# A scanned oscillator network with a gated unit behind it: the unit's products regrouped between the network's stages

### What does this kernel compute?

```python
def derivative(q, p, drive):                       # network, 256 units, batch 32
    i_couple = tanh(q) @ coupling.T
    dq = q - q**3 / 3 - p + drive + i_couple + bias
    dp = 0.08 * (q + 0.7 - 0.8 * p)
# four such stages (Runge-Kutta) make a step: q, p -> clip(q_next), clip(p_next)
x = x + q_trace
def cell(h, x):                                    # gated unit, one call per step
    gi = x @ W_ih + b_ih                           # i_r, i_z, i_n
    gh = h @ W_hh + b_hh                           # h_r, h_z, h_n
    r, z = sigmoid(i_r + h_r), sigmoid(i_z + h_z)
    n = tanh(i_n + r * h_n)
    return (1 - z) * n + z * h
x = x + h_trace
x = x + sample(x, grid=cond)
x = x + attend_and_normalise(x)
```

### Which lines change?

The bias product becomes four products of 32 columns each. Whole groups replace halves: input group 0 moves from stages two and three to stage three, input group 1 from three and four to four, and both recurrent groups go behind the coupling of stage four (one half group stood before it). ScalarE reads the gates ahead of showing p to PSUM, and the update gate's copy comes after that. The bias parts are made in a tile of their own from the first stage on and are copied over at the end of the first step. The warm-up has 95 products in place of 92.

```diff
                 if n == 0:
-                    act.wait_ge(coupled, 2)
+                    act.wait_ge(staged, 1)
                     act.wait_ge(ld_bias, 16)
-                    nc.scalar.copy(bmov[0:8, :], bsrc[:, :]).then_inc(part_ready, 1)
-                else:
+                    nc.scalar.copy(bstg[0:8, :], bsrc[:, :]).then_inc(part_ready, 1)
+                elif n == 1:
                     act.wait_ge(rest_ready, 1)
                     nc.scalar.copy(bprt[:, :], bres[:, :]).then_inc(part_ready, 1)
-                    nc.scalar.copy(bmov[32:40, :], bres[:, :]).then_inc(bias_act, 1)
+                    nc.scalar.copy(bstg[32:40, :], bres[:, :]).then_inc(part_ready, 1)
+                else:
+                    act.wait_ge(part_ready, 3)
+                    act.wait_ge(bias_ready, 1)
+                    act.wait_ge(coupled, 2)
+                    nc.scalar.copy(bmov[0:72, :], bstg[0:72, :]).then_inc(bias_act, 1)
+                    act.wait_ge(ld_kb, 16)
+                    nc.scalar.copy(bselb[:, :], bselw[:, :]).then_inc(bias_act, 1)
...
                     if s == 1:
+                        if unit:
+                            gate_rz(t - 2)
                         if network:
                             show_p(t)
                         if unit:
-                            gate_rz(t - 2)
-                    if t == 0 and s == 3:
-                        bias_part(0)
-                    if t == 0 and s == 4:
-                        bias_part(1)
-
-                        act.wait_ge(ld_kb, 16)
-                        nc.scalar.copy(bselb[:, :], bselw[:, :]).then_inc(bias_act, 1)
+                            gate_z(t - 2)
+                    if t == 0 and s != 2:
+                        bias_part((0, 1, 2)[s // 2])
...
             def gate_bias():
 
-                nc.tensor.matmul(gates[:, 0:N], bselb[:, :], bmov[:, :], start=True, stop=False, skip_group_check=True)
+                for j in range(J):
+                    nc.tensor.matmul(gates[32 * j:32 * j + 32, 0:N], bselb[:, 32 * j:32 * j + 32], bmov[:, :], start=True, stop=False,
+                                     skip_group_check=True)
...
                 gate_bias()
-                pe.wait_ge(x1_ready, t + 1)
-                pe.wait_ge(ld_ih[0], 16)
-                gate_x(0, 0, 2)
 
                 pe.wait_ge(t_ready, t * 4 + 2)
                 couple(2)
...
                 inject(3, 2, q2[:, :], False)
-                gate_x(0, 2, 4)
-                pe.wait_ge(ld_ih[1], 16)
-                gate_x(1, 0, 2)
+                pe.wait_ge(x1_ready, t + 1)
+                pe.wait_ge(ld_ih[0], 16)
+                gate_x(0)
 
                 pe.wait_ge(t_ready, t * 4 + 3)
                 couple(3)
...
                 inject(4, 3, q3[:, :], False)
-                gate_x(1, 2, 4)
+                pe.wait_ge(ld_ih[1], 16)
+                gate_x(1)
+
+                pe.wait_ge(t_ready, t * 4 + 4)
+                couple(4)
                 pe.wait_ge(hT_ready, t + 1)
                 pe.wait_ge(ld_hh, 32)
-                gate_h(0, 0, 2)
-
-                pe.wait_ge(t_ready, t * 4 + 4)
-                couple(4)
-                gate_h(0, 2, 4)
-                gate_h(1, 0, 4)
+                gate_h(0)
+                gate_h(1)
...
-            for _ in range(92):
+            for _ in range(95):
...
                 if t == 0:
 
-                    bias_rest(bsrc[:, :], 1, bres[:, :], rest_ready)
                     pool.wait_ge(rest_ready, 1)
                     pool.wait_ge(grid_ready, 1)
-                    bias_rest(bres[:, :], 2, bmov[64:72, :], bias_ready)
+                    bias_rest(bres[:, :], 2, bstg[64:72, :], bias_ready)
...
             z34(0)
+            bias_rest(bsrc[:, :], 1, bres[:, :], rest_ready)
```

More of the change, by code:

```diff
@@ L141, in build @@
         bmov = sb("bmov", [P, N], BF16)
+        bstg = sb("bstg", [P, N], BF16)
         x1 = sb("x1", [P, W])
@@ L221, in build @@
             sem("rn_ready"), sem("pre_ready"), sem("un_ready"), sem("hB_ready"), sem("hT_ready"))
-        first_act, xh_ready = sem("first_act"), sem("xh_ready")
+        first_act, xh_ready, staged = sem("first_act"), sem("xh_ready"), sem("staged")
         middle_act = sem("middle_act")
@@ L377, in gate_rz, with gate_z @@
                                      ACT.Tanh, scale=0.5).then_inc(rz_ready, 1)
+            def gate_z(u):
                 act.wait_ge(rz_ready, u + 3)
@@ L562, in gate_bias, with gate_x, gate_h @@
             def gate_bias():
-                nc.tensor.matmul(gates[:, 0:N], bselb[:, :], bmov[:, :], start=True, stop=False, skip_group_check=True)
-            def gate_x(r, first, last):
-                for j in range(first, last):
+                for j in range(J):
+                    nc.tensor.matmul(gates[32 * j:32 * j + 32, 0:N], bselb[:, 32 * j:32 * j + 32], bmov[:, :], start=True, stop=False,
+                                     skip_group_check=True)
+            def gate_x(r):
+                for j in range(J):
                     nc.tensor.matmul(gates[32 * j:32 * j + 32, 0:192], x1[:, 32 * r:32 * r + 32],
                                      wih[:, r, j, :], start=False, stop=False, skip_group_check=True)
-            def gate_h(r, first, last):
-                for j in range(first, last):
+            def gate_h(r):
+                for j in range(J):
                     ins = nc.tensor.matmul(gates[32 * j:32 * j + 32, 64:256], hT[:, 32 * r:32 * r + 32],
@@ L593, in step @@
                 pe.wait_ge(clipped, 2 * t + 2)
-                pe.wait_ge(onto_ready, 2)
                 inject(2, 0, z[:, 1, :], True)
@@ L617, in step @@
                 pe.wait_ge(q_kept, t * 4 + 2)
-                pe.wait_ge(onto_ready, 4)
+                pe.wait_ge(onto_ready, 3)
                 inject(4, 0, z[:, 3, :], True)
@@ L638, in last_products @@
                 pe.wait_ge(x1_ready, T + 1)
-                gate_x(0, 0, 4)
-                gate_x(1, 0, 4)
+                gate_x(0)
+                gate_x(1)
                 pe.wait_ge(hT_ready, T + 1)
-                gate_h(0, 0, 4)
-                gate_h(1, 0, 4)
+                gate_h(0)
+                gate_h(1)
             pe.wait_ge(zeroed, 1)
-            for _ in range(92):
+            for _ in range(95):
                 nc.tensor.matmul(p_gru[1][0:32, 0:32], bmov[:, 0:32], bmov[:, 0:32], start=True, stop=True, skip_group_check=True)
@@ L746, in _ @@
             nc.gpsimd.memset(bmov[:, :], 0.0).then_inc(zeroed, 1)
+            nc.gpsimd.memset(bstg[:, :], 0.0).then_inc(staged, 1)
             nc.gpsimd.memset(score[:, :, :], 0.0).then_inc(zeroed, 1)
@@ L762, in bias_rest @@
                 pool.wait_ge(part_ready, part)
-                nc.gpsimd.tensor_tensor(out_ap, source, (bmov[0:8, :], bprt[:, :])[part - 1], ALU.subtract).then_inc(signal, 1)
+                nc.gpsimd.tensor_tensor(out_ap, source, (bstg[0:8, :], bprt[:, :])[part - 1], ALU.subtract).then_inc(signal, 1)
             def z1(t):
@@ L984, in next_q @@
                 if t == 0 and s == 1:
-                    dve.wait_ge(onto_ready, 3)
+                    dve.wait_ge(onto_ready, 2)
                 nc.vector.scalar_tensor_tensor(out=q_psum, in0=bank[s], scalar=RATE[s], in1=other[:, :], op0=ALU.mult,
@@ L1083, in _ @@
             dve.wait_ge(ld_kon, 16)
-            scaled_identity(0).then_inc(onto_ready, 1)
-            cubic(0, 1)
-            for n in range(1, 3):
+            for n in range(3):
                 ins = scaled_identity(n)
             ins.then_inc(onto_ready, 1)
+            cubic(0, 1)
             for n in range(3, 6):
```

### What did one profiled run look like?

The page is one execution under the profiler, slowest core; times in us unless marked ns, Lnnn a source line. Parts: engine busy times, 40 slices in busy tenths (PEclk is TensorE's granted clock), DMA queues, the critical chain, the costliest instruction groups (busy, mean ns, idle before and its releaser), DMA issues.

```text
span 187.1 us, 19035 instructions
## 1 busy us (share of the span) xinstructions
PE 173.6 (93%) x8061; PEld 134.5 (72%) x8061; DVE 144.0 (77%) x783; ACT 143.8 (77%) x652; POOL 131.8 (70%) x345
## 2 busy tenths in 40 slices
PE   7779999999999999999999999999999997997920
PEld 6557777777777777777787777777777775655810
DVE  1657888888888888888888888888888883515894
ACT  4437788888888888888888888888888888634620
POOL 3454668888888888888888888787677773373293
PEclk9999999999999999999999999999999999999996
DMA  5824005110020002000300030005500000000006
GB/s 137 306 83 153 18 16 196 38 76 0 4 88 25 2 2 102 11 0 2 106 6 2 2 114 0 2 0 160 176 4 2 0 2 4 0 4 0 0 0 224
DMA packets 5366, 9.66 MB, mean 52 GB/s; under 512 B 1112, under 2 KB 3168, under 8 KB 5344
## 3 DMA queue, kind: packets, MB, share of 16 engines
q1 hardware_dynamic: 4336, 8.76, 13.7%
q10 hardware_dynamic: 1008, 0.68, 1.2%
HBM read 8.36 MB, written 1.08 MB: 50 GB/s over the span
## 4 chain that ended last, share of the span: by engine, by line
PE 82%; DVE 6%; issue 3%; DMA 3%; POOL 2%; ACT 1%; SPq 1%; DVEq 0%; POOLq 0%
PE p_x L549 22%; PE p_x L557 21%; PE p_gru L575 15%; PE p_gru L569 13%; PE p_x L672 4%; PE p_gru L564 3%; DMA wih<-in_w_ih_dram 3%; PE p_x L584 1%; DVE p_x L1176 1%; PE p_gru L699 1%; DVE st L1162 1%; PE p_x L684 1%; PE p_l L692 0%; DVE mv L1168 0%; DVE p_x L986 0%
## 5 line engine op out<-in xcount | busy, mean ns | idle before, releaser
L557 PE MATMUL p_x<-t_full,coup 128*32 128x32 f32 x4096 | 63.7, 199 | 0.0
L557 PEld LDWEIGHTS p_x<-t_full,coup 128*32 128x32 f32 x4096 | 49.8, 111 | 16.8 <-ACT t_full L402 14.7
L569 PE MATMUL p_gru<-wih,x 128*32 128x192 f32 x528 | 51.3, 329 | 1.6 <-issue 1.0
L575 PE MATMUL p_gru<-whh,hT 128*32 128x192 f32 x528 | 44.2, 330 | 0.5 <-DVE hT L1037 0.5
L402 ACT ACTIVATE t_full<-p_x 128x64 f32<-128x64 f32 x127 | 28.5, 224 | 20.3 <-DVE p_x L986 16.3
L549 PE MATMUL p_x<-z,onto 128*32 128x64 f32 x1024 | 42.3, 228 | 0.5 <-POOL z L767 0.5
L549 PE MATMUL p_x<-q,onto 128*32 128x64 f32 x1536 | 42.0, 219 | 0.0
L352 ACT ACTIVATE dist<-ixb,kon 128x256 f32<-128x256 f32 x64 | 31.8, 500 | 0.1
L549 PEld LDWEIGHTS p_x<-q,onto 128*32 128x32 f32 x1536 | 31.5, 110 | 0.0
L986 DVE SCALAR_TENSOR_TENSOR p_x<-p_x,g 128x64 f32<-128x64 f32 x96 | 21.9, 228 | 10.0 <-PE p_x L557 7.2
L549 PEld LDWEIGHTS p_x<-z,onto 128*32 128x32 f32 x1024 | 24.3, 108 | 6.3 <-POOL z L767 2.9
(11 more groups left out here) (122 smaller groups left out, 313.0 us busy)
## 6 DMA issues: line engine op xcount, KB each, us to landing
ixb<-grid_scratch SPq DMA_DIRECT2D x8, 512.0 KB, 3.5
wih<-in_w_ih_dram SPq DMA_DIRECT2D x2, 384.0 KB, 5.1
whh<-in_w_hh_dram SPq DMA_DIRECT2D x2, 384.0 KB, 3.8
out_dram<-drv SPq DMA_DIRECT2D x4, 128.0 KB, 1.8
out_dram<-drv ACTq DMA_DIRECT2D x4, 128.0 KB, 1.9
xT<-in_x_dram SPq DMA_DIRECT2D x1, 448.0 KB, 3.9
coup<-in_coup_t_dram SPq DMA_DIRECT2D x1, 256.0 KB, 3.3
xT<-in_x_dram SPq DMA_DIRECT2D x1, 256.0 KB, 3.0
```

Of the source, the lines that this page charges most:

```text
L557: ins = nc.tensor.matmul(bank[s][32 * j:32 * j + 32, 32 * rnn:32 * rnn + 32], coup[:, rm, P * rnn + 32 * j:P * rnn + 32 * j + 32], t_full[ ...
L569: nc.tensor.matmul(gates[32 * j:32 * j + 32, 0:192], x1[:, 32 * r:32 * r + 32], wih[:, r, j, :], start=False, stop=False, skip_group_check ...
L575: ins = nc.tensor.matmul(gates[32 * j:32 * j + 32, 64:256], hT[:, 32 * r:32 * r + 32], whh[:, r, j, :], start=False, stop=(r == R - 1), sk ...
```

### What were the times without the change?

| | before |
|---|---|
| time, median of 3 (us) | 189.24 (189.0 to 189.81) |
| the profiled execution's time (us) | 189.0 |
| its span (us) | 187.1 |
| TensorE matmul busy | 173.6 us, 93% |
| VectorE busy | 144.0 us, 77% |
| ScalarE busy | 143.8 us, 77% |
| GpSimd busy | 131.8 us, 70% |
| granted TensorE clock, mean | 0.991 |
| input products L569 | x528, 329 ns each |
| recurrent products L575 | x528, 330 ns each |
| coupling L557 | x4096, 199 ns each |

### Faster or slower?

Run time went down by 1.5%.

| | before | after |
|---|---|---|
| time, median of 4 (us) | 189.33 (189.0 to 189.81) | 186.57 (186.19 to 186.69) |
| ratio after/before, 95% interval | | 0.9849 (0.9823 to 0.9875) |
| span of the profiled execution (us) | 187.1 | 184.7 |

What follows compares the result with a forecast made beforehand. It took stage two's coupling as delayed, and the unit's own chain (VectorE's transpose before stage three's next state) as bounding steps with table work: 189.2 - 1.0 (loop) - 0.5 (early bias) = 187.7 us, between 185.8 and 189.1 us.

Steps and rivals of the forecast that it cites:

- stage two's coupling should end 0.11 us earlier: Loop, stage two: with four bias tiles draining in time, the coupling ends 0.11 us earlier, against 0.57 us before.
- why it was late: Stage two's coupling takes 0.57 us because a bias product and half an input group stand directly before it; stage three's 0.46.
- the recurrent products hardly grow: Behind stage four: recurrent products grow from 12 to 16 instructions, but their 0.84 us should hardly grow.
- The slower case: Sixteen recurrent products end about 0.1 us later, delaying gates and transpose: 2.4 us over 24 steps, about 190.4 us; slower: 0.08.
- 0.1 us in seven steps, at most 0.02 us in 24: Loop: about seven steps without GpSimd table work gain 0.1 us; some 24 with it, 0.02 at most; 1.0 us.
- early bias, 0.5 us: Start: GpSimd's bias remainder (0.67 us) stands before step one's first table; made early, it gives back 0.5 us.

### Why was the prediction right, and what it missed?

The change saved 2.8 us (186.57 against 189.33 us, ratio 0.9849, interval 0.9823 to 0.9875). The main cause of that outcome is in the start, which brought 1.60 of the 2.43 us by which the changed kernel leads at its last step: about 0.8 us because a standstill of TensorE in the first step ended at 9.17 us in place of 9.94, 0.62 us by the early bias, and 0.2 us by step one's shorter stage. The loop brought 0.83 us. The prediction was 187.7 us, between 185.8 and 189.1 us; it held the time and the direction, and its likeliest time was 1.1 us too long. The two terms that it added up, 1.0 us for the loop and 0.5 us for the bias, measured 0.83 and 0.62 us, so its sum was right for its own reasons. The standstill came on top; that this too was a gain, and not a loss, was luck.

- **Step: "stage two's coupling should end 0.11 us earlier".** Right. The coupling takes 0.46 us in place of 0.57 us, and the stage 1.08 in place of 1.19 us in every undisturbed step.
- **Step: why it was late.** The prediction named a bias product and half an input group together, and that was the cause: each without the other did no harm. With the old order of products and four bias tiles the stage took 1.08 us; with four tiles as the only edit of the old kernel also 1.08 us; and with one wide bias and no half group 1.08 us as well. With the four tiles as the only edit, steps 2 to 30 fell from 132.21 to 131.25 us, so the loop would have gained as much without the regrouping. Behind a wide bias the half group began 0.34 us after the step's first state, behind tiles 0.18 us. The Trainium skill, TensorEngine Tiling (Array Packing), section Tiling Modes, says that tiles work independently and that a change of the tiling mode drains the engine; the 0.22 us from the wide bias to the half group against 0.12 us from the tiled bias agree with it, though no run here tells a drain from plain occupation of the four tiles.
- **Step: the recurrent products hardly grow.** Right: 0.86 us for sixteen, 0.84 us for twelve. The slower case (one more column pass) did not come.
- **Step: 0.1 us in seven steps, at most 0.02 us in 24.** Right in kind, 1.0 us forecast and 0.83 us measured. Steps without table work on GpSimd fell from 4.53 to 4.42 us, but step 29 rose to 4.69 us, for a reason not found, so steps 26 to 30 gained 0.30 us. The 24 steps ahead of them gained 0.53 us, 0.02 us each as forecast: up to step 17 most stayed at 4.54 us, where stage two gave 0.11 us and the stage behind the transpose took it back (1.13 to 1.23 us), and most of steps 18 to 25 took 4.49 in place of 4.53 us. That the table work holds the middle steps was shown in one step only: with that work moved behind the unit's state, step 3 took 4.42 in place of 4.54 us. As an edit of the whole loop it failed (191.87 us), since GpSimd then came late with the next step's table.
- **Step: early bias, 0.5 us.** Undersized by little. With the bias made late again the distance from the first step's last state to step one's first was 1.80 us, with the early bias 1.18 us.
- **The step that was missing: the first step's standstill.** The forecast does not have it. In the first step TensorE stops inside an input group with nothing to wait for that the profile names. Counting the warm-up products and those of the first step (without the eight of the small warm-up loop), it stopped after the same number, 215, in all ten profiled executions, whether the warm-up had 92 or 95 products, so it is tied to a place in the instruction stream and not to a piece of data. What its end follows is in the traces: TensorE went on 1.2 to 1.5 us behind the end of a 16384-byte packet of the kind "instruction" on DMA queue 8 in all ten, at 9.94 us behind 8.69 us in the kernel before and at 9.17 us behind 7.73 us in the changed one. With the wait for the first weights put back, with the bias made late, and with the old order of products it still went on at 9.1 to 9.2 us, so none of these three moved it. With 92 warm-up products in the changed kernel the time was 188.62 us, its ratio to the kernel before 0.9921 in place of 0.9849; with 95 in the kernel before it fell by a ratio of 0.9946 (0.9919 to 0.9973), 1.0 us. The diff's smallest line, which the prediction did not price at all, is worth about as much as the whole loop. A still earlier end would bring little: where it came at 8.73 us, step one began only 0.10 us sooner, held by the recurrent weights.

What stays open is why three products move that packet, and whether they alone do. It started at 7.7 to 8.5 us with 92 products and at 6.3 to 6.8 us in six of seven traces with 95, but at 7.6 us in the seventh, the kernel before with 95. That the packet brings TensorE's own instructions is read from the fixed place and the steady distance; its record names no engine. Nor does a run tell what ScalarE's new order, or the scaled identities that VectorE now makes earlier, did to the start. The Trainium skill, Runtime: NRT & Kernel Launch, section Instruction fetch mechanics, says that an engine's stream is refilled in blocks of 16 KiB, 256 instructions. The packet's 16384 bytes and the fixed place agree with a border of such blocks.

### What carries over to other kernels?

Where TensorE's work is tiled by columns, look at a product over all columns with a tiled group between it and the product that is waited for: tile it, or leave nothing between them. Either was worth 0.11 us in its stage here. Before a gain is summed over all steps, look for what else ends in the same place: here a transpose 0.17 us ahead of the next state left 0.02 us of 0.11 in 24 of the 32 steps, on average. Price every line that moves instructions ahead of a loop, warm-up counts too, and read the first pass of a loop by itself. If the engine stands there with nothing to wait for, count its instructions up to that place in two kernels and look for packets of the kind "instruction"; after an edit ahead of the loop, try the count of warm-up products again.

### What was not expected of the hardware?

- A standstill of TensorE at a fixed place of the instruction stream, 1.02 and 1.14 us in the two kernels, and 2.52 us in an execution of the changed kernel with 92 warm-up products. It ended 1.2 to 1.5 us behind an instruction packet in all ten traces.
- It can cost twice: after the 2.52 us the granted clock was 0.50 from 11 to 13 us. The five executions of that kernel with the lowest mean clock (0.975 to 0.983) had spans of 187.0 to 187.4 us, the others 185.0 to 185.7 us.
- A wait can be free when a standstill follows: 1.39 us more in one stage, by a wait put back ahead of it, left the coupling behind the standstill at 9.26 us against 9.27 us, and the span at 184.7 us.
- The time outside the span was 1.8 to 3.5 us; a kernel whose median span was 1.4 us shorter (186.2 against 187.6 us) showed no difference in time (ratio 0.9986, 0.9953 to 1.0019).
